# Token gathers written out with fixed index columns, two-gram indices first, large memsets on POOL

### What does this kernel compute?

```python
def tok(byte_sequence, tables, proj_w, proj_b):      # byte_sequence [16, 256]
    parts = []
    for n, table in zip((2, 3, 4), tables):          # tables [25000, 128] f32
        ids = 0
        for j in range(n):                           # rolling hash of each window
            ids = (ids * 64 + byte_sequence[:, j:j + S - n + 1]) % 25000
        parts.append(placed_at_center(table[ids]))   # [16, 256, 128]
    return einsum('bsk,dk->bsd', concat(parts), proj_w) + proj_b

h = tok(x, ...)                                      # [16, 256, 128]
h = h + attention(layernorm(h))    # its qkv is normalised by mean and variance over ALL tokens
h = h + moe(layernorm(h))          # 32 experts, top 2 of them for each token
```

### What was edited?

The index ring and its copies are removed; all 96 gathers are written out, each with its own fixed column of `ids`. The two-gram hash is finished, turned and cast alone, and the two-gram gathers of batches 0 and 1 are issued first; the other two hashes follow, turned into another bank. Six memsets move from DVE to POOL, ahead of the gathers. The halo of the tokens is loaded by four DMAs instead of two, and the body's load doesn't wait for a memset.

```diff
-            sp.wait_ge(sem("tok_clear"), 1)
             sp.dma_start(tok_i[:, HALO:HALO + P], xr).then_inc(sem("tok_in"), 16)
-            sp.dma_start(tok_i[1:NT, 0:HALO], xr[0:NT - 1, P - HALO:P]).then_inc(sem("tok_in"), 16)
-            sp.dma_start(tok_i[0:NT - 1, HALO + P:], xr[1:NT, 0:2]).then_inc(sem("tok_in"), 16)
+            sp.wait_ge(sem("tok_clear"), 2)
+            half = NT // 2
+            sp.dma_start(tok_i[half:NT, 0:HALO], xr[half - 1:NT - 1, P - HALO:P]).then_inc(sem("tok_in"), 16)
+            sp.dma_start(tok_i[1:half, 0:HALO], xr[0:half - 1, P - HALO:P]).then_inc(sem("tok_in"), 16)
+            sp.dma_start(tok_i[0:half, HALO + P:], xr[1:half + 1, 0:2]).then_inc(sem("tok_in"), 16)
+            sp.dma_start(tok_i[half:NT - 1, HALO + P:], xr[half + 1:NT, 0:2]).then_inc(sem("tok_in"), 16)
...
-            pool.memset(tok_i[:, :], 0).then_inc(sem("tok_clear"), 1)
+            pool.memset(tok_i[:, 0:HALO], 0).then_inc(sem("tok_clear"), 1)
+            pool.memset(tok_i[:, HALO + P:], 0).then_inc(sem("tok_clear"), 1)
...
+            pool.memset(gramsT_mem[:, :], 0.0).then_inc(sem("cleared"), 1)
+            pool.memset(xs[:, :, :, :], 1.0).then_inc(sem("cleared"), 1)
+            pool.memset(veo[:, :, :, :, :], 0.0).then_inc(sem("cleared"), 1)
+            pool.memset(row_mem[:, :], 0.0).then_inc(sem("cleared"), 1)
+            pool.memset(seen[:, :, :, :], 0.0).then_inc(sem("cleared"), 1)
+            pool.memset(picks[:, :, :, :], 0.0).then_inc(sem("cleared"), 1)
+
+            def gather(b, n, t):
+                u = b % 2
+                pool.indirect_dma_start(grams[:, u, t, n, :], None, emb[n],
+                                        bass.IndirectOffsetOnAxis(ap=ids[:, b * TPB + t, n:n + 1], axis=0))\
+                    .then_inc(sem(f"grams_in{u}"), 16)
+
             pool.wait_ge(sem("ids_made"), 1)
-            def gather(b, u):
-                hold(pool, sem(f"grams_in{u}"), ...)
-                pool.tensor_copy(id_ring[:, u, :].rearrange("p (t n) -> p t n", n=NG),
-                                 ids[:, bass.ds(b * TPB, TPB), :]).then_inc(sem("ids_staged"), 1)
-                hold(pool, sem("ids_staged"), b + 1)
+            for b in range(2):
+                for t in range(TPB):
+                    gather(b, 0, t)
+            pool.wait_ge(sem("ids_made"), 2)
+            for b in range(2):
+                for t in range(TPB):
+                    for n in range(1, NG):
+                        gather(b, n, t)
+            for b in range(2, B):
                 hold(pool, sem("grams_used"), b - 1)
                 for t in range(TPB):
                     for n in range(NG):
-                        k = t * NG + n
-                        pool.indirect_dma_start(grams[:, u, t, n, :], None, emb[n],
-                                                bass.IndirectOffsetOnAxis(ap=id_ring[:, u, k:k + 1], axis=0))\
-                            .then_inc(sem(f"grams_in{u}"), 16)
-            steps(pool, 0, 2, 7, 2, B - 1, gather)
+                        gather(b, n, t)
...
-            for n in range(NG):
-                last = pe.transpose(bank[0][:, n * NT:(n + 1) * NT], hsh[:, n, 1:], ident[0:NT, 0:NT])
+            pe.transpose(bank[0][:, 0:NT], hsh[:, 0, 1:], ident[0:NT, 0:NT]).then_inc(sem("ids_turned"), 1)
+            pe.wait_ge(sem("hashed"), 2)
+            for n in range(1, NG):
+                last = pe.transpose(bank[6][:, n * NT:(n + 1) * NT], hsh[:, n, 1:], ident[0:NT, 0:NT])
             last.then_inc(sem("ids_turned"), 1)
...
+            pe.wait_ge(sem("cleared"), 6)
...
-            dve.memset(gramsT[:, :, :, :], 0.0)
-            dve.memset(xs[:, :, :, :], 1.0)
-            dve.memset(veo[:, :, :, :, :], 0.0)
-            dve.memset(row[:, :, :, :], 0.0)
-            dve.memset(seen[:, :, :, :], 0.0)
-            chain(dve.memset(picks[:, :, :, :], 0.0))
-            dve.wait_ge(sem("tok_in"), 48)
+            dve.wait_ge(sem("tok_in"), 80)
...
+            def first_ids():
+                dve.wait_ge(sem("ids_turned"), 1)
+                dve.tensor_copy(ids[:, :, 0], bank[0][:, 0:NT]).then_inc(sem("ids_made"), 1)
+
+            push(hsh[:, 0, :], tok_f[:, HALO - 2:HALO - 2 + P + 1], 0, tok_f[:, HALO - 1:HALO + P])
+            wrap(slice(0, 1))
             dve.sem_inc(sem("hashed"), 1)
-            dve.wait_ge(sem("ids_turned"), 1)
-            dve.tensor_copy(ids[:, :, :].rearrange("p t n -> p n t"), ...)
+            push(hsh[:, 1, :], hsh[:, 0, :], 1, tok_f[:, HALO:HALO + P + 1], first_ids)
+            push(hsh[:, 2, 1:], hsh[:, 1, 0:P], 1, tok_f[:, HALO + 1:HALO + P + 1])
+            wrap(slice(1, NG))
+            dve.sem_inc(sem("hashed"), 1)
+            dve.wait_ge(sem("ids_turned"), 2)
+            dve.tensor_copy(ids[:, :, 1:].rearrange("p t n -> p n t"), ...)
```

More of the change, by code:

```diff
@@ L166, in build @@
         ids = sb("ids", [P, NT, NG], U32)
-        id_ring = sb("id_ring", [P, 2, TPB * NG], U32)
         grams_mem = sb("grams_mem", [P, 2 * TPB * NG * C], F32)
@@ L360, in _ @@
                       allow_small_or_imprecise_dtypes=True).then_inc(sem("iotas"), 1)
-            pool.wait_ge(sem("ids_made"), 1)
-            def gather(b, u):
-                hold(pool, sem(f"grams_in{u}"), 16 * TPB * NG * ((b - u) // 2) if isinstance(b, int)
-                      else 8 * TPB * NG * (b - u))
-                pool.tensor_copy(id_ring[:, u, :].rearrange("p (t n) -> p t n", n=NG),
-                                 ids[:, bass.ds(b * TPB, TPB), :]).then_inc(sem("ids_staged"), 1)
-                hold(pool, sem("ids_staged"), b + 1)
+            pool.memset(gramsT_mem[:, :], 0.0).then_inc(sem("cleared"), 1)
[9 more added lines that the diff above has]
+                    .then_inc(sem(f"grams_in{u}"), 16)
+            pool.wait_ge(sem("ids_made"), 1)
+            for b in range(2):
[7 more added lines that the diff above has]
+            for b in range(2, B):
                 hold(pool, sem("grams_used"), b - 1)
@@ L865, in _ @@
             dve.memset(eps[:, :], EPS)
-            dve.memset(four[:, :], CAP)
-            dve.memset(gramsT[:, :, :, :], 0.0)
-            dve.memset(xs[:, :, :, :], 1.0)
-            dve.memset(veo[:, :, :, :, :], 0.0)
-            dve.memset(row[:, :, :, :], 0.0)
-            dve.memset(seen[:, :, :, :], 0.0)
-            chain(dve.memset(picks[:, :, :, :], 0.0))
-            dve.wait_ge(sem("tok_in"), 48)
+            chain(dve.memset(four[:, :], CAP))
+            dve.wait_ge(sem("tok_in"), 80)
@@ L874, in _, with push @@
             chain(dve.tensor_copy(tok_f[:, :], tok_i[:, :]))
-            def push(dst, h, j):
+            def push(dst, h, j, token, between=None):
                 n = dst.shape[-1]
                 t, q = h_t[:, 0:n], h_q[:, 0, 0:n]
-                token = tok_f[:, HALO + P + j - n:HALO + P + j]
                 chain(dve.scalar_tensor_tensor(out=t, in0=h, scalar=float(VOCAB), in1=token, op0=ALU.mult, op1=ALU.add))
                 chain(dve.tensor_scalar(q, t, 1.0 / HASHED, BIG, ALU.mult, ALU.add))
+                if between is not None:
+                    between()
@@ L884, in push @@
                 chain(dve.tensor_scalar(q, q, -BIG, -float(HASHED), ALU.add, ALU.mult))
                 chain(dve.tensor_tensor(dst, t, q, ALU.add))
[L888 to L893, removed]
@@ L894, in _, with wrap @@
-            dve.sem_inc(sem("hashed"), 1)
-            dve.wait_ge(sem("ids_turned"), 1)
-            dve.tensor_copy(ids[:, :, :].rearrange("p t n -> p n t"),
-                            bank[0][:, 0:NG * NT].rearrange("p (n t) -> p n t", n=NG)).then_inc(sem("ids_made"), 1)
+            def wrap(grams_of):
+                chain(dve.tensor_scalar(h_q[:, grams_of, 1:], hsh[:, grams_of, 1:], 0.0, float(HASHED), ALU.is_lt, ALU.mult))
+                chain(dve.tensor_tensor(hsh[:, grams_of, 1:], hsh[:, grams_of, 1:], h_q[:, grams_of, 1:], ALU.add))
@@ L899, in _ @@
+            wrap(slice(1, NG))
+            dve.sem_inc(sem("hashed"), 1)
+            dve.wait_ge(sem("ids_turned"), 2)
+            dve.tensor_copy(ids[:, :, 1:].rearrange("p t n -> p n t"),
+                            bank[6][:, NT:NG * NT].rearrange("p (n t) -> p n t", n=NG - 1)).then_inc(sem("ids_made"), 1)
             dve.wait_ge(sem("ident_made"), 1)
```

### Where does the old version spend its time?

The page is one execution under the profiler, slowest core; times in us unless marked ns, Lnnn a source line. Parts: engine busy times, 40 slices in busy tenths (PEclk is TensorE's granted clock), DMA queues, the critical chain, the costliest instruction groups (busy, mean ns, idle before and its releaser), DMA issues. The chain is left out here.

```text
span 489.5 us, 12195 instructions
## 1 busy us (share of the span) xinstructions
PE 355.7 (73%) x2936; PEld 293.4 (60%) x2937; DVE 301.5 (62%) x1312; ACT 238.6 (49%) x581; POOL 287.2 (59%) x354
## 2 busy tenths in 40 slices
PE   1126455554557989999998835999999999999300
PEld 1125454454554546666665512999999999999200
DVE  7622323232333588999998561777777777777297
ACT  0121121212122289888897323677777777777100
POOL 1777767776750012687888774366666566666461
PEclk9996755566688799999999556899999999999755
DMA  2153535354549000011111111233222222210194
GB/s 54 47 173 113 170 114 176 113 166 120 155 133 242 2 1 2 23 47 41 35 39 45 52 50 50 71 95 93 82 79 81 77 81 83 65 41 12 40 359 117
DMA packets 52968, 43.27 MB, mean 88 GB/s; under 512 B 7606, under 2 KB 49346, under 8 KB 52942
## 3 DMA queue, kind: packets, MB, share of 16 engines
q1 hardware_dynamic: 40558, 26.03, 19.1%
q0 software_dynamic: 8160, 14.84, 9.4%
q10 hardware_dynamic: 4224, 2.10, 1.5%
HBM read 30.15 MB, written 14.81 MB: 92 GB/s over the span
## 5 line engine op out<-in xcount | busy, mean ns | idle before, releaser
L421 POOL DMA_INDIRECT results<-row_mem,pair_i x95 | 93.3, 982 | 67.3 <-issue 51.8
L376 POOL DMA_INDIRECT grams_mem<-in_L_tok_emb,id_ring x96 | 92.4, 963 | 38.2 <-issue 24.4
L676 PE MATMUL bank<-row_mem,att_mem 128*128 128x128 f32 x760 | 101.9, 278 | 0.0
L676 PEld LDWEIGHTS bank<-row_mem,att_mem 128*128 128x128 f32 x760 | 93.9, 194 | 0.1
L1195 DVE SCALAR_TENSOR_TENSOR gramsT_mem<-bank,att_mem,gramsT_mem 128x128 f32<-128x128 f32 x190 | 57.9, 346 | 41.9 <-ACT gramsT_mem L827 38.5
L827 ACT ACTIVATE gramsT_mem<-bank,att_mem 128x128 f32<-128x128 f32 x190 | 59.3, 363 | 49.3 <-PE bank L676 49.3
L412 POOL DMA_INDIRECT regions<-row_mem,slot x64 | 63.0, 985 | 18.9 <-issue 15.2
L486 PE MATMUL bank<-ident,grams_mem 128*128 128x128 f32 x96 | 23.8, 419 | 61.9 <-DMA grams_mem<-in_L_tok_emb,id_ring 61.9
L690 PE MATMUL bank<-wd,gramsT_mem 128*128 x380 | 63.3, 289 | 0.0
L835 ACT ACTIVATE att_mem<-wgu_mem 128x516 f32 x95 | 60.0, 631 | 0.5 <-issue 0.4
L486 PEld LDWEIGHTS bank<-ident,grams_mem 128*128 128x128 f32 x96 | 17.8, 216 | 65.5 <-DMA grams_mem<-in_L_tok_emb,id_ring 42.0
(11 more groups left out here) (241 smaller groups left out, 633.3 us busy)
## 6 DMA issues: line engine op xcount, KB each, us to landing
grams_mem<-regions SPq DMA_DIRECT2D x95, 66.0 KB, 1.8
wgu_mem<-in_L_ffn_Wg SPq DMA_DIRECT2D x16, 256.0 KB
wgu_mem<-in_L_ffn_Wu SPq DMA_DIRECT2D x16, 256.0 KB
wd<-in_L_ffn_Wd SPq DMA_DIRECT2D x16, 256.0 KB
wgu_mem<-results SPq DMA_DIRECT2D x8, 512.0 KB, 7.5
regions<-pad_row SPq DMA_DIRECT2D x1, 2112.0 KB, 11.6
out_h<-h_all ACTq DMA_DIRECT2D x8, 256.0 KB, 2.6
grams_mem<-in_L_tok_emb,id_ring POOLq DMA_INDIRECT x96, 2.6
```

Of the source, the lines that this page charges most:

```text
L376: pool.indirect_dma_start(grams[:, u, t, n, :], None, emb[n], bass.IndirectOffsetOnAxis(ap=id_ring[:, u, k:k + 1], axis=0))\
L421: pool.indirect_dma_start(results, bass.IndirectOffsetOnAxis(ap=pair_i[:, u, :], axis=0), yy[:, u % YR, :], None, bounds_check=NPAIR - 1, ...
L676: last = pe.matmul(bank[u % 2][:, c * P:(c + 1) * P], wr[:, u % WR, c * P:(c + 1) * P], xgT[:, u % 2, :], start=True, stop=True)
```

### How long did it take before?

| what | value |
|---|---|
| time, median of 3 runs | 490.08 us (489.34 to 490.23) |
| span of the profiled execution | 489.5 us |
| POOL busy over the span | 287.2 us (59%) |
| PE busy over the span | 355.7 us (73%) |
| 96 gathers (L376), busy on POOL | 92.4 us, mean 963 ns |
| POOL idle just before those gathers | 38.2 us |
| stretch 72 to 146 us: POOL busy, PE busy, granted clock | 52.23 us, 40.39 us, 0.65 |

### What happened to the run time?

The edit saved 2.5% of the run time.

The changed kernel takes 478.56 us, median of 4 runs (477.95 to 479.57), against 490.15 us (489.34 to 491.41, 4 runs) of the kernel before: ratio 0.9751, 95% interval 0.9718 to 0.9783. The ratio is an estimate of its own and not the quotient of the two medians. By the medians it is 11.6 us less; 13.6 us were forecast. The profiled execution has a span of 476.8 us and took 478.66 us.

What follows compares the result with a forecast made beforehand. The stage was taken as bound by POOL's 96 serial gathers, with the rest waiting for statistics over all batches. Gathers 9.9 us plus start 3.7 us gave 13.6 us off 490.08 us: 476.5 us, range 474.0 to 481.0 us.

Steps and rivals of the forecast that it cites:

- The term of the gathers: POOL's 96 gathers, first to last: without index copies and their waits, 131.7 us becomes 121.8 us, 9.9 us less.
- the wait on the grams buffer: Between batches on POOL: this wait is kept, so 14 waits of some 0.15 us remain, gaps 0.30 to 0.55 us.
- The term of the start: Before the first gather: one hash instead of three brings it from 11.91 to about 8.2 us, 3.7 us earlier.
- the memsets on POOL to be free: At the start on POOL: the moved memsets fit into its 8.17 us of idle time.
- the four early gathers cover the other two hashes: At the start on POOL: four early gathers, 5 us, hide the two hashes computed later.
- The other engines follow the faster pace: PE, DVE and ACT wait for gathers in every batch, so they follow the faster pace; no separate size given.
- The rival: POOL's written-out program stalls loading instructions: 0.2 us before each of 96 gathers, 19 us, about 496 us; slower 0.04.
- the main step: Between batches on POOL: the index copy, 0.20 us, and 0.83 us until the next gather make a batch 8.30 us.

### Why was the prediction right, and where its terms were off?

**The main cause: the index copy between the batches.** The kernel's first stage is a queue of 96 gathers on POOL, and everything after it waits for statistics over all batches. The copy of each batch's six indices and the waits that belong to it stood in that queue. Removing them, with fixed index columns in gathers written out and with hashes, memsets and token loads left as they were, gave 479.45 us, ratio 0.9764 to the kernel before (0.9715 to 0.9812); the whole change gave 478.56 us, ratio 0.9751 (0.9718 to 0.9783). The two intervals overlap, so no time here shows that the rest of the change adds anything. The stretch from first to last gather fell from 131.72 to 119.71 us with that part alone and to 119.94 us with all of it. Writing the gathers out while keeping the copies changed nothing: 490.94 us, ratio 0.9983 (0.9958 to 1.0008). So neither the loop nor its registers cost the time. Per batch it is the copy's 0.20 us and 0.83 us behind it, less the 0.30 us that stand between any two gathers: 0.73 us at the last border. Over all fifteen borders 15.91 us stood between gathers before and 4.62 us after, 11.29 us less; the rest of the 11.78 us is in the gathers themselves, 957 ns on the mean against 963 ns. What part of the 0.73 us is the copy's and what is the waits' was not separated.

**The term of the gathers was forecast at 9.9 us and measured 11.8 us.** The prediction kept some 0.15 us at each of 14 batch borders for the wait on the grams buffer. No such remainder is in the trace: at a border the gap is 0.30 to 0.31 us, as between any two gathers. The 2.1 us put down for those waits were nothing.

**The term of the start was forecast at 3.7 us and measured 2.5 us.** The prediction took the memsets on POOL to be free, because POOL was idle there. That step failed: they held up DVE's token cast, which took 2.40 us instead of 0.22 us and ended at 6.48 us, just after the last memset at 6.40 us. With the six memsets back on DVE the cast took 0.22 us and the first gather came at 8.16 us, close to the 8.2 us that had been forecast, instead of 9.39 us. That the four early gathers cover the other two hashes came true: the remaining indices were written by 12.49 us, and the fifth gather began at 14.68 us, 0.30 us behind the fourth. The Trainium skill, in the page "SBUF — State Buffer", section "Who interferes with whom", states that VectorE and GpSimd (DVE and POOL here) share a port pair, that a cast can take it when its operands meet the conditions for that, and that the other engine then waits and isn't merely slowed. The trace agrees with a wait: the cast that began at 4.08 us ended at 6.48 us, and the one that began at 4.24 us in the changed kernel with a spare gather ended at 6.48 us too. The wait went on past the memset that was under way, until the last of the memsets had ended. Which port held the cast no run here shows, nor what the tokens' arrival at 4.08 us would be worth with the memsets placed behind the cast.

**"The other engines follow the faster pace" was not quite true at the end.** The prediction let the whole gain at the gathers arrive at the end. The last gather came 14.30 us earlier, but the first operation that reads the finished statistics only 12.35 us. With the shorter period the last batch's rows arrive while DVE and TensorE still work on the batch before: TensorE's turn of the last batch has no wait for its DMA any more and is over at 133.56 us, but DVE copies it only at 134.28 us, right behind the normalisation of batch 14. Before, the turn and that normalisation ended almost together, at 147.06 and 147.09 us, and the copy followed at 147.09 us.

How much is given back differs between executions. From the start of the last gather to the statistics it took 10.45 us before the change, 11.10 us with fixed columns alone, 11.21 us in the changed kernel with the six memsets back on DVE, and 12.40 us in the changed kernel. So 0.65 to 0.76 us is common to the executions with the shorter period, which is some 0.75 us shorter a batch; that the one follows from the other is argued and not shown. Another 1.2 to 1.3 us stands only in the changed kernel's profiled execution. About half of that came in at batch 14, whose turn began 124.96 - 121.78 = 3.18 us after its last gather, against 125.70 - 123.15 = 2.55 us with fixed columns alone; why it was late stays open. An earlier start isn't lost by this: with the memsets back on DVE the last gather started 2.82 us before that of fixed columns alone, and the statistics 2.71 us before. A spare gather put ahead of the last six, meant to show how much later they may come, doesn't settle it: the last one started 0.96 us later and the statistics moved by -0.13 us, but in that execution batch 14 was done 1.70 us earlier, and DVE waited 1.67 us for the last batch.

**The rest.** From the statistics to the end little changed, 335.07 against 335.42 us. The spans differ by 489.5 - 476.8 = 12.7 us, the medians by 11.6 us; executions for which both are known took 1.8 to 1.9 us more than their span, so the profiled execution of before was probably some 1.2 us over its median. The rival, a long program on POOL that stalls while its instructions load, didn't come true: the mean gather took 957 ns, and the gaps stayed 0.30 us, with 96 gathers written out instead of 24.

So the measured 478.56 us lies inside the forecast range of 474.0 to 481.0 us, and the main step, that the copy and its wait pace the gathers, held. The sum of 476.5 us came close in part by luck: the term of the gathers was 1.9 us too small, that of the start 1.2 us too large, and the 1.95 us given back at the end were not in it, so that the errors partly cancel.

### What carries over to other kernels?

On a queue that sets the pace, count everything between two of its long operations: a 0.20 us copy with a wait for its end cost 0.73 us a batch, and reading the indices in place removed it. Before moving work to an idle engine, look at what the other engines do in that time, because memsets on an idle POOL made a cast on DVE eleven times as long. When one stage gets faster, ask at its last step who is next in line: the end can then be set by the batch before, as by the normalisation of batch 14 here. And compare such an end in more than one execution: between runs with the same pace it differed by 1.3 us.

### What did the runs show of the hardware that was not expected?

- DVE's token cast of 32x132 elements took 0.22 us at 5.02 us with no large memsets on POOL and 2.40 us beside five of them that followed one another without a gap. By its end at 6.48 us, just after the last of them at 6.40 us, it waited for all that were left, not only for the one under way when it began; with a start 0.16 us later (the run with the spare gather, 4.24 us, 2.24 us long) it ended at 6.48 us too.
- A satisfied wait with a no-operation behind it, ahead of an indirect DMA on POOL, cost nothing that the trace shows: 0.30 to 0.31 us between gathers with and without it.
